# Gate of two 3x3 convolutions: loaded as two rows and spread over channels by TensorE, in place of broadcast loads

## The diff under test

The gate of a unit is loaded as 4 x 2 rows of 512 values into partitions 32t and 32t+1. TensorE multiplies each pair by a selection matrix, which gives the gate on all 128 partitions in the four `mids` banks, once `mix` has read them and between the two halves of the products into `ends`. ScalarE copies the four banks to `mult` in one instruction. The products of the next unit into `mids` wait for this copy. VectorE's order with a gate becomes mix of unit k, last difference of unit k+1, multiply (and add) of unit k-1, join of unit k.

```diff
+            def load_gate(k):
+                p, r0 = units[k]
+                reach(sp, gate_spread, k - 1)
+                for m in range(2):
+                    rows = mul[2 * p + m, r0:r0 + R, :].rearrange("(f q r) w -> q f (r w)", f=2, q=2)
+                    for q in range(2):
+                        t = 2 * m + q
+                        sp.dma_start(gate[k % 2][32 * t:32 * t + 2, :], rows[q]).then_inc(gate_loaded[k % 2], 16)
...
-                        if mul is not None:
-                            sp.dma_start(mult[k % 2][half(f), m], mul[2 * p + m, r:r + RB, :].partition_broadcast(C))\
-                              .then_inc(extra_loaded[k % 2], 16)
...
             for k in range(NU + 3):
+                if mul is not None and there(k - 1):
+                    load_gate(k - 1)
...
+            def spread_gate(k):
+                for m in range(2):
+                    for q in range(2):
+                        t = 2 * m + q
+                        mm = nc.tensor.matmul(mids[:, m, q, :], sel[32 * t:32 * t + 2, :], gate[k % 2][32 * t:32 * t + 2, :],
+                                              start=True, stop=True)
+                return mm
...
                 reach(pe, mixed, 2 * k)
+                if mul is not None:
+                    reach(pe, gate_copied, k)
                 products(k, mids, (1, 2)).then_inc(mids_summed, 1)
...
-                products(k, ends, (0, 3)).then_inc(ends_summed, 1)
+                if mul is None:
+                    products(k, ends, (0, 3)).then_inc(ends_summed, 1)
+                else:
+                    products(k, ends, (0, None))
+                    if k == 0:
+                        pe.wait_ge(sel_loaded, 16)
+                    pe.wait_ge(gate_loaded[k % 2], 64 * (k // 2 + 1))
+                    pe.wait_ge(mixed, 2 * (k + 1))
+                    spread_gate(k).then_inc(gate_spread, 1)
+                    products(k, ends, (None, 3)).then_inc(ends_summed, 1)
...
+            def copy_gate(k):
+                act.wait_ge(gate_spread, k + 1)
+                reach(act, multiplied, k - 1)
+                act.activation(mult[k % 2][:].rearrange("c m r w -> c (m r w)"), mids[:].rearrange("c m q s -> c (m q s)"),
+                               ACT.Copy).then_inc(gate_copied, 1)
...
                 if there(k):
                     copy(k)
+                if mul is not None and there(k):
+                    copy_gate(k)
                 if relu_after and there(k - 1):
                     relu(k - 1)
...
             for k in range(NU + 1):
+                if mul is not None and there(k):
+                    mix(k)
                 if there(k + 1):
                     last_difference(k + 1)
                 if post and there(k - 1):
                     after(k - 1)
-                if there(k):
+                if mul is None and there(k):
                     mix(k)
...
```

More of the change, by code:

```diff
@@ L170, in _, with conv3x3 @@
             then(dve.tensor_tensor(n.gauss[:, 4:6], tmp[:, 4:6], tmp[:, 0:2], ALU.mult))
-def conv3x3(nc, name, srcs, weights, dst, pad, size, func, scale, bias, mul=None, add=None, relu_after=False, grown_from=None):
+def conv3x3(nc, name, srcs, weights, dst, pad, size, func, scale, bias, mul=None, add=None, relu_after=False, grown_from=None, spread=None):
     H = W = size
@@ L188, in conv3x3 @@
     per = len(by_pool)
-    extra = (4 if mul is not None else 0) + (4 if add is not None else 0)
+    extra = 4 if add is not None else 0
     post = mul is not None or add is not None
@@ L207, in conv3x3 @@
         mult = [sb(f"mul{k}", [P, 2, RB, W]) for k in range(2)] if mul is not None else None
+        gate = [sb(f"gate{k}", [P, BANK]) for k in range(2)] if mul is not None else None
+        sel = sb("sel", [P, P]) if mul is not None else None
         more = [sb(f"add{k}", [P, 2, RB, W]) for k in range(2)] if add is not None else None
@@ L214, in conv3x3 @@
                                       *[f"{nm}_{k}" for nm in ("extra_loaded", "stored", "low_loaded") for k in range(2)],
-                                      "edges_made", "low_quarter_made", "columns_made", "wide_quarter_made", "slab_grown", "widths_zeroed"))
+                                      "edges_made", "low_quarter_made", "columns_made", "wide_quarter_made", "slab_grown", "widths_zeroed", "sel_loaded", "gate_spread", "gate_copied", "gate_loaded_0", "gate_loaded_1"))
         (block, w_loaded, w_step, zeroed, v_made, last_v, mids_summed, ends_summed, copied, mixed, joined, scaled, multiplied, added,
@@ L219, in conv3x3 @@
         low_loaded = v[19 + SLABS:21 + SLABS]
-        edged, quartered, widened, wide_quartered, grown, widths_zeroed = v[21 + SLABS:]
+        edged, quartered, widened, wide_quartered, grown, widths_zeroed, sel_loaded, gate_spread, gate_copied = v[21 + SLABS:30 + SLABS]
+        gate_loaded = v[30 + SLABS:]
         done = relued if relu_after else added if add is not None else multiplied if mul is not None else scaled
@@ L259, in load_low @@
                     sp.dma_start(t[:, L - 1:L, :], grown_from[p, :, H // 2 - 1:H // 2, :]).then_inc(low_loaded[k % 2], 16)
+            def load_gate(k):
[6 more added lines that the diff above has]
+                        sp.dma_start(gate[k % 2][32 * t:32 * t + 2, :], rows[q]).then_inc(gate_loaded[k % 2], 16)
             def load_extra(k):
                 p, r0 = units[k]
-                reach(sp, added if add is not None else multiplied, k - 1)
+                reach(sp, added, k - 1)
                 for m in range(2):
@@ L282, in _ @@
             sp.dma_start(raw[:].rearrange("c s a b o -> c (s a b) o"), weights).then_inc(w_loaded, 16)
+            if mul is not None:
+                sp.dma_start(sel[:], spread).then_inc(sel_loaded, 16)
             for k in range(NU + 3):
+                if mul is not None and there(k - 1):
+                    load_gate(k - 1)
                 if g and there(k):
@@ L310, in products @@
                 for q, j in enumerate(js):
+                    if j is None:
+                        continue
                     for s in range(ns):
@@ L403, in after @@
                 dve.wait_ge(scaled, k + 1)
-                dve.wait_ge(extra_loaded[k % 2], 16 * extra * (k // 2 + 1))
+                if extra:
+                    dve.wait_ge(extra_loaded[k % 2], 16 * extra * (k // 2 + 1))
                 if mul is not None:
+                    dve.wait_ge(gate_copied, k + 1)
                     dve.tensor_tensor(o, o, mult[k % 2][:], ALU.mult).then_inc(multiplied, 1)
@@ L2268, in network @@
         gate_of = lambda k: gated[k].rearrange("p m h w -> (p m) h w")
-        conv3x3(nc, "c1_", [r0], a.conv1_w, r1a, 1, S0, ACT.Relu, n.bn[:, 0:1], n.bn[:, 1:2], mul=gate_of(0))
-        conv3x3(nc, "c2_", [r1a], a.conv2_w, r1, 0, S0, ACT.Identity, n.bn[:, 2:3], n.bn[:, 3:4], mul=gate_of(1), add=r0, relu_after=True)
+        conv3x3(nc, "c1_", [r0], a.conv1_w, r1a, 1, S0, ACT.Relu, n.bn[:, 0:1], n.bn[:, 1:2], mul=gate_of(0),
+                spread=a.select[:, 32:32 + P])
+        conv3x3(nc, "c2_", [r1a], a.conv2_w, r1, 0, S0, ACT.Identity, n.bn[:, 2:3], n.bn[:, 3:4], mul=gate_of(1), add=r0, relu_after=True,
+                spread=a.select[:, 32:32 + P])
         wavelet(nc, n, "wa2_", planes(r1), planes(u2), (a.wave, a.resize))
```

## The program it belongs to

```python
m1  = p1 * (p1 >= 0.5)                       # p1 = sigmoid(3x3 conv of x to one channel)
nm1 = conv(m1, gauss(sigma1))                # one gate value per image and pixel
out1 = relu(bn(conv(x, conv1_w, 1)))         # 64 -> 64 channels, 3x3, on 128 x 128
out1 = out1 * nm1                            # the same gate for all 64 channels
...                                          # nm2 is made from x in the same way
out2 = bn(conv(out1, conv2_w, 1)) * nm2
return relu(out2 + residual)
```

## The kernel as it stood

| what | value |
|---|---|
| median of 3 runs (lowest to highest) | 7184.2 us (7184.01 to 7198.22) |
| profiled execution, and its span | 7202.03 us, 7200.2 us |
| TensorE / VectorE / ScalarE / GpSimd busy over the span | 73% / 74% / 60% / 55% |
| products of a unit into `mids`, into `ends` (first gated convolution, 5911 to 5923 us) | 5.38 us, 5.36 us |
| VectorE: sum, difference, each half of the join (mean) | 1.21, 1.21, 1.22, 1.22 us |
| VectorE: gate multiply in both (shortest, median, longest) | 2.28, 2.70, 4.23 us |
| VectorE: residual add of the second (mean) | 2.29 us |
| gate loads: issue on the queue (shortest, median, longest); issue to landing (median) | 0.45, 0.69, 6.17 us; 8.8 us |
| float32 matmul from 32 rows to 128 columns x 512 in a later stage | 0.69 us; the three in 6600 to 6620 us start together on different row groups |

### One profiled run, no edit

The page is one execution under the profiler, slowest core; times in us unless marked ns, Lnnn a source line. Parts: engine busy times, 40 slices in busy tenths (PEclk is TensorE's granted clock), DMA queues, the critical chain, the costliest instruction groups (busy, mean ns, idle before and its releaser), DMA issues. The chain is left out here.

```text
span 7200.2 us, 88278 instructions
## 1 busy us (share of the span) xinstructions
PE 5239.9 (73%) x30006; PEld 1851.6 (26%) x30006; DVE 5325.5 (74%) x5895; ACT 4307.2 (60%) x4626; POOL 3963.1 (55%) x1456
## 2 busy tenths in 40 slices
PE   8896777677777677789767775325798657688797
PEld 2672111111111111123411112112233222254462
DVE  6114999899999899956289975635787377687795
ACT  2225999899999899967189972111122312345657
POOL 6562999899999899800089922114575244300000
PEclk9998999999999999999899997757899888899898
DMA  6557111111113100077610042322337879944445
GB/s 196 170 197 232 24 24 24 47 71 24 24 24 47 47 36 36 12 195 198 136 51 12 1 104 65 50 35 73 116 114 210 240 213 246 249 116 148 166 125 196
DMA packets 889458, 773.04 MB, mean 107 GB/s; under 512 B 448402, under 2 KB 777896, under 8 KB 867064
## 3 DMA queue, kind: packets, MB, share of 16 engines
q1 hardware_dynamic: 846712, 755.00, 37.8%
q10 hardware_dynamic: 42368, 13.17, 0.9%
HBM read 486.65 MB, written 281.36 MB: 107 GB/s over the span
## 5 line engine op out<-in xcount | busy, mean ns | idle before, releaser
L1369 POOL TENSOR_TENSOR ag_D<-ag_X 128x2048 f32<-128x2048 f32 (+15 forms) x920 | 2818.4, 3096 | 838.0 <-DMA ag_X<-h 724.7
L1433 PE MATMUL ag_slot<-ag_S,ag_w 128*128 128x512 bf16 x4960 | 1499.5, 385 | 832.4 <-DVE ag_J L1473 765.4
L1473 DVE TENSOR_TENSOR ag_J<-ag_J,ag_slot 128x1024 f32<-128x1024 f32 x1220 | 1431.9, 1215 | 84.4 <-DMA ag_J<-xj 47.3
L1483 DVE SCALAR_TENSOR_TENSOR ag_J<-ag_slot,ag_J 128x1024 f32<-128x1024 f32 (+11 forms) x1660 | 1460.6, 932 | 0.0
L1400 ACT ACTIVATE ag_slot<-ag_D 128x1024 f32<-128x1024 f32 x1240 | 1271.1, 1025 | 164.4 <-DVE ag_J L1483 99.1
L1384 ACT ACTIVATE ag_A<-ag_D 128x2048 f32<-128x2048 f32 x620 | 1174.2, 1894 | 0.0
L1433 PEld LDWEIGHTS ag_slot<-ag_S,ag_w 128*128 128x128 bf16 x4960 | 282.4, 97 | 2263.9 <-DVE ag_J L1473 1367.1
L1426 PE MATMUL ag_dist<-ag_A,ag_given 128*32 128x512 f32 x4960 | 662.6, 607 | 23.2
L1392 ACT ACTIVATE ag_S<-ag_dist,ag_limit 128x512 bf16<-128x512 f32 x620 | 470.6, 759 | 1.1 <-PE ag_dist L1426 1.1
L305 POOL TENSOR_TENSOR c_v<-c_slab 128x1152 f32<-128x1152 f32 x96 | 243.2, 2561 | 392.4 <-DMA c_slab<-r 206.2
L316 PE MATMUL dc_mids<-dc_v,dc_w_sum 64*64 64x512 f32 (+2 forms) x2304 | 231.5, 559 | 134.7 <-DVE dc_w_sum L453 134.7
(11 more groups left out here) (228 smaller groups left out, 8457.0 us busy)
## 6 DMA issues: line engine op xcount, KB each, us to landing
ag_X<-h SPq DMA_DIRECT2D x18, 2048.0 KB, 12.9
xj<-ag_J SPq DMA_DIRECT2D x18, 2048.0 KB, 7.4
c_mul<-gated SPq DMA_DIRECT2D x128, 256.0 KB, 8.8
wa_x<-r SPq DMA_DIRECT2D x128, 256.0 KB, 2.9
u<-wa_x SPq DMA_DIRECT2D x128, 256.0 KB, 2.4
mn_x<-u SPq DMA_DIRECT2D x64, 512.0 KB, 5.5
cpe_band<-in_band SPq DMA_DIRECT2D x16, 1792.0 KB, 8.5
gr_hj<-h SPq DMA_DIRECT2D x168, 128.0 KB, 2.9
```

The costliest lines, as they stand in the source:

```text
L1369: pool.tensor_tensor(self.tile_part(self.d[u % self.DEPTH][:], u, piece), self.span(g, axis, there, there + hi - lo), self.span(g, axis, l ...
L1433: mm = self.nc.tensor.matmul(self.slot[v % self.SLOTS][:, b, :], self.w[:, weights + 2 * h + b, :], self.s[u % 3][:], start=False, stop=Tr ...
L1473: dve.tensor_tensor(best, best, new, ALU.max).then_inc(self.dve_steps, 1)
L1483: dve.scalar_tensor_tensor(out=best, in0=self.slot_part(v, lo, hi), scalar=-1.0, in1=best, op0=ALU.mult, op1=ALU.max)\
```

## On the chip

The kernel needs nearly the same time, 0.37% more.

The changed kernel takes 7217.4 us, the kernel before 7194.7 us (medians of 7 runs each): the ratio of the means is 1.0037, with a 95% interval of 1.0026 to 1.0049. It is slower by 22.6 us in the medians, about a third of a per cent. The two profiled executions took 7227.8 and 7202.0 us.

A forecast was written before the change was run, and what follows sets the result against it. Time per unit of two 16-unit pipelines was taken to bound the kernel: first convolution 10.6 to about 13.1 us, 40 us lost; second 16.1 to about 15.2, 14 us won; net about +26 us, 7210 us, range 7180 to 7240.

The forecast's parts named there:

- The sign: Whole kernel: slower by a net of about 26 us; chances slower 0.64, same 0.20, faster 0.16.
- TensorE's wait within its own unit: Each unit: TensorE waits for ScalarE's copy, 1.0 us, sums and differences, 2.3, and handovers, 0.4, before the spread.
- a longer loop over VectorE and ScalarE: Copy, mix, last difference, multiply, join, finish, handovers: 12.0 to 13.6 us in the first convolution, 14.3 to 15.9 in the second.
- TensorE's unit becomes 12.7 us: Each unit: middle products 5.4, copy 1.0, sums and differences 2.3, handovers 0.4, spread about 0.9, last products 2.7 us.
- the 10.6 us taken for a unit before: First convolution before the change: time per unit from multiply to multiply, forecast to become about 13.1 us, 40 us lost.
- The second convolution falls from 16.1 to 15.2 us per unit: Second convolution: the 3.1 us wait for loads ends, the loop takes most of it back; 14 us won over 16 units.
- Transfers limit nothing in the first convolution: First convolution before the change: VectorE and ScalarE's serial loop fills the 10.6 us unit, TensorE's 10.7 us is as full.
- the way to the other side: Both convolutions: less GpSimd interference on VectorE, loops fall to TensorE's 12.7 us, +34 and -54 us, 7164 us; faster 0.16.

## Review

### Why the prediction was right

The main cause of the measured outcome, +0.37%: the change moved the gate onto TensorE's own path. Within each unit of the first convolution TensorE now waits 1.05 us until ScalarE's copy and VectorE's sum and difference have freed the middle banks, then spreads the gate for 1.14 us, and in nine of its 16 units it runs the products behind it at a granted clock of about 0.60, 1.69 us longer. The first convolution went from 11.17 to 13.67 us per unit. With gate loads, spread and gate copy left out, the rest of the change took 11.11 us; with the spread placed behind a third of the last products, so that the gap was filled, 12.22 us. The second convolution, where the loads had kept the DMA engines full, won 1.6 us per unit, which does not pay for it: +37.5 us, -24.4 us and 7.6 us at the start, between the convolutions and at the end, +20.7 us in the two profiled executions.

The sign was right, and so was one of the two reasons given for the first convolution, TensorE's wait within its own unit; the other, a longer loop over VectorE and ScalarE, does not set it. That the size came out so close (+26 us forecast on 7184.2 us, +22.6 us measured) is in part luck: two pairs of errors cancel, one within the first convolution and one between the second and the edges, as the points below show.

Point by point:

- **"TensorE's unit becomes 12.7 us: middle products, copy, sum and difference, spread, last products."** Right: 12.65 us in the short units. The wait was 1.05 us as the sum had it; the spread took 1.14 us against an estimate of 0.9.
- **Clock.** Not foreseen: the long units are 14.34 us, at half the clock for part of their last products. This is 1.02 us per unit on average (13.67 against 12.65), two fifths of the loss in the first convolution. That the forecast still gave +2.5 us per unit, exactly what was measured, comes from two errors that cancel: the 10.6 us taken for a unit before was the distance of two neighbouring multiplies, where units of 10.3 and 12.4 us mostly alternate and the mean is 11.17; and 13.1 us was taken after, where the mean is 13.67.
- **"A second loop, over VectorE and ScalarE, closes at 12.0 to 13.6 us in the first convolution."** There is such a loop, but it was oversized: with loads, spread and gate copy left out it sets the unit at 11.1 us, and in the changed kernel TensorE, not this loop, sets the first convolution. Its upper end had VectorE's work too long: multiply up to 3.0 us and last difference up to 2.3 were carried over from the kernel before, where they ran beside GpSimd; in the new order they mostly fall where GpSimd is idle, and take 2.29 and 1.35 us in each unit. Its lower end has these times right and is still 0.9 us too long: 0.5 us were put on for handovers, which do not show, since in this loop most instructions start about 0.1 us ahead of the end of the one before.
- **"The second convolution falls from 16.1 to 15.2 us per unit, since the loop takes back most of what the loads cost."** Right in kind, mis-sized: 15.90 to 14.28, so 1.6 us per unit were won and not 0.9. With loads and spread both out it takes 13.49 us, with only the loads' bytes out of the kernel before 13.47. So the loads had cost 2.4 us per unit, and the change gives 0.8 of them back. In the second convolution the loop does set the unit, at 13.5 us and not at the 14.3 to 15.9 of the forecast, wherever TensorE's clock holds; the units of 14.3 and 16.0 us are the ones in which it falls behind the spread: the last products behind the spread of 6212.9 us took 5.40 us in place of 2.81.
- **"Transfers limit nothing in the first convolution."** Right: with the gate's bytes cut from 1 MB to 32 KB per unit, it took 11.26 us per unit against 11.17, though the DMA engines' share of busy time had been 0.90.
- **"Both loops fall to TensorE's 12.7 us, and the kernel ends faster", the way to the other side.** The condition on VectorE came true, but in the first convolution TensorE did not stay at 12.7 us (13.67 on average), and the second stayed at the loop's 13.5 us or above.
- **Edges.** The forecast counted 16 equal units and no edges. They cost 0.5 us at the start, 4.4 us between the convolutions, where the first one drains and the second fills, and 2.7 us at the end. These 7.6 us cover most of the 10 us by which the gain in the second convolution was put too low (14 us against 24.4), the second pair of errors that cancel.

### What to carry to other kernels

Work moved from a queue that has slack onto the engine that sets the unit must be costed with its waits: where it is put among that engine's work decides more than how long it runs. Here four small matmuls of 1.14 us cost 2.6 us per unit of the first convolution in one place and 1.1 us a few matmuls later, because in the first place TensorE had to wait for another engine, and its clock fell in most units behind that wait. And what loads cost is seen in the stage where transfers are full: the same loads cost 2.4 us per unit in one convolution and nothing in the other.

### What the runs showed of the hardware

- TensorE's clock fell behind its waits, and the spread is not needed for that. In the changed kernel 1.05 us idle and 1.14 us of matmuls that use 2 rows of the array stood ahead of the last products of every unit of the first convolution; the clock fell in nine of the 16 units and stayed at 1.00 in seven. With the spread moved so that only 0.18 us of gap stood ahead of it, it stayed at 1.00 in all of them; in the second convolution of that kernel, where the gap ahead of the spread was 1.45 to 1.76 us in eleven units, it fell in four. Without any spread (loads, spread and gate copy left out), gaps of 1.27 to 1.32 us in the second convolution left it at 1.00, and each of seven gaps of 2.68 to 4.00 us was followed by a fall. Two of these gaps:

```profile
6114.31 7.08 PE L330 MATMUL c_ends<-c_v,c_w 64*64 64x512 f32 x48 [2.68 <-POOL c_v L317]
...
6127.85 5.38 PE L330 MATMUL c_ends<-c_v,c_w 64*64 64x512 f32 x48 [1.31 <-DVE c_out L427]
```

  The granted clock is 0.75 from 6114.4 to 6121.2 us and 1.00 from 6128.0 to 6133.2 us. In the kernel before, gaps of 1.64 to 1.85 us ahead of the middle products left it at 1.00 over the first convolution. In the changed kernel 24 matmul instructions took 2.81 us at 1.00 and 4.50 us at 0.60. The Trainium skill, in "TensorE: Matmul & The Clock Gate", section "What's actually happening", describes such a gate, which is set by recent activity and has a full and a half level; the trace agrees, with a granted clock of 1.00 in one unit and 0.60, a mix of both, in the next. What precisely tips it stays open: no run changed the gap and the thin matmuls one by one at the same place.
- VectorE's multiply of 128 x 2048 takes 2.28 us, and up to 4.2 us when it starts while GpSimd works on its differences; the sum and the difference of the mix, of which one input is in the accumulation banks, take 1.21 us in both cases. The timeline of the kernel before, with its gate loads cut to 2 partitions, shows it:

```profile
5930.60 7.41 POOL L307 TENSOR_TENSOR c_v<-c_slab 128x1152 f32<-128x1152 f32 x3 [4.96 <-PE c_ends L318]
...
5935.94 4.22 DVE L408 TENSOR_TENSOR c_out<-c_out,c_mul 128x2048 f32<-128x2048 f32 x1
...
5940.90 4.19 POOL L307 TENSOR_TENSOR c_v<-c_slab 128x1152 f32<-128x1152 f32 x2 [2.89 <-PE c_ends L318]
5941.21 1.21 DVE L394 TENSOR_TENSOR c_less<-c_one,c_mids 128x1024 f32<-128x1024 f32 x1
```

  The multiply's start lies 2.1 us before the end of GpSimd's third difference (5930.60 + 7.41 = 5938.01), and it is 1.9 us longer. The Trainium skill, in "SBUF — State Buffer", section "SBUF: two separate sides", says that VectorE instructions with two SBUF inputs and GpSimd lock each other out of a shared port for a whole instruction; the trace agrees, by the 1.9 us that the multiply lost to the 2.1 us that were left of GpSimd's work.
